# Two attention and feed-forward layers on one core: the opening's work in another order

## The chip, the cores and the metric

The kernel runs on one core of a Trainium2 chip. Its time is that of one launch on the device in microseconds (us), the median of several runs. The kernel before takes 946.16 us (three runs, 944.98 to 946.4).

## The reference

The input x is (8, 256, 256): 8 sequences of 256 positions with 256 features. ctx is of the same shape and gives keys and values to both attentions. Four residual steps follow one another, all in f32:

```
x = x + xattn0(layernorm(x), ctx)       # 16 heads of 16; biases; softmax, probabilities clipped at 1e-12
x = x + ffn0(layernorm(x))              # blockwise FP4 rounding of x and of the weights (16 values a block)
x = x + xattn1(layernorm(x), ctx, mask) # 16 heads of 64, a mask on the keys
x = x + ffn1(layernorm(x))              # 256 -> 1024 -> 256, piecewise linear GELU on a grid of 2^-8
```

`ffn0` quantises and dequantises w_gate, w_up (704 x 256) and w_down (256 x 704): of each block of 16 weights the largest magnitude over 6 is the scale, the scaled weights are rounded to the FP4 grid and multiplied by the scale again.

## The kernel before

The five engines have a program each, written out by hand, and wait for each other through semaphores. The positions are worked in 4 groups of 512 (2 sequences). Group 0 has an opening, then each group has a middle part (`fp4_and_layer1`); between two groups lies a crossing that ends the last layer of one and begins attention 0 of the next; after the last comes a closing. All eight PSUM banks (128 x 512 f32) are given out by lists of jobs: `jobs_layer0(with_last_layer)` lists which job takes which bank and in which turn, False for the opening and True for the crossings. A job may be written when the job before it in its bank is drained (`wait_free`), and be read when it is filled.

Attention 0 of a group goes like this. Keys ("k0", two chunks of 128 rows) and queries ("q0", two chunks) are products of 512 columns; ScalarE copies each key chunk out with its bias (`layer0_keys`, line 655) and each query chunk into two scaled halves (`layer0_query`, line 626). The normalised inputs are transposed on TensorE first (`transpose_xn`, line 1244) and copied out by ScalarE (`layer0_inputs`, line 550). The values ("v0", four tiles) go out through VectorE, which adds the bias (line 1029). Then 32 units (a head and a sequence each) run in 8 rounds of four: scores on TensorE (`layer0_scores`, line 1376), row maxima on VectorE (line 1043), exponentials on ScalarE (line 671), reciprocal and normalisation on VectorE (lines 1048 and 1051), transposes on TensorE (`layer0_transposes`, line 1251), copies by ScalarE (line 556), and the weighted sums on TensorE (`layer0_weighted`, line 1399). Rounds 0 to 3 read query chunk 0 and key chunk 0, rounds 4 to 7 the others. Among the rounds stand the key products of attention 1 (`layer1_key`, TensorE line 1236, ScalarE line 632).

In the opening the FP4 weights are prepared as well, in pieces: VectorE finds scales and scales a piece (`scale_piece`, lines 829 to 835), ScalarE makes its step sizes (`piece_steps`, line 664), VectorE rounds it (`round_piece`, lines 845 and 847, and 850 for piece 0), and GpSimd multiplies pieces 1 to 4 by their scales (line 470). `scale_piece(1)` waits for all the weight rows, w_down's among them. VectorE's order is: layer norm, `scale_piece(0)`, `query_masks`, `round_piece(0)`, `scale_piece(1)`, row maxima of round 0, the values' four additions, four normalisations, `round_piece(1)`, row maxima of round 1, and so on, unchanged by the edit. GpSimd meanwhile scales a bias (line 492), adds a bias to x (line 488) and makes the mask's biases (line 474).

ScalarE's order in the opening is a list of calls at the end of its program:

```
            layer0_keys(opening_pass)
            layer0_inputs(opening_pass)
            piece_steps(0)
            act.wait_ge(query_mask, 6)
            for c in range(KEY_CHUNKS):
                layer0_query(opening_pass, c)
            piece_steps(1)
```

Of the kernel before, what the change touches and what calls it, by code (L numbers as in the profile page):

```python
# [15 lines left out]
TILES = GROUP // P  # L16
# [28 lines left out]
ROUNDS0 = UNITS // 4  # L45
# [3 lines left out]
KEYS_AHEAD = 1  # L49
# [45 lines left out]
def jobs_layer0(with_last_layer):  # L95

    jobs = Jobs()
    for c in range(KEY_CHUNKS):
        jobs.add(("k0", c), c)
    if with_last_layer:  # L100
        for t in range(TILES):
            jobs.add(("v0", t), 4 + t)
    for h in range(HALVES):
        jobs.add(("xT0", h), h if with_last_layer else 2 + h)
    if with_last_layer:
        jobs_last_hidden(jobs)
    for c in range(KEY_CHUNKS):
        jobs.add(("q0", c), c)
    if with_last_layer:
        jobs_last_out(jobs)  # L110
        for m in range(KEYS_AHEAD):
            jobs.add(("k1", m), 5)
    else:
        for t in range(TILES):
            jobs.add(("v0", t), 4 + t)
    for i in range(UNITS):
        jobs.add(("s0", i), i % 4)
        jobs.add(("t0", i), 4 + i % 2)
    for w in range(WEIGHTED0):
        jobs.add(("pv0", w), 6)  # L120
    for r in range(1, ROUNDS0 + 1):
        if not with_last_layer or r > KEYS_AHEAD:
            jobs.add(("k1", r - 1), 7)
        if not with_last_layer and 0 <= r - WEIGHTS_FROM < WEIGHTS_AMONG_HEADS:
            jobs.add(("w", r - WEIGHTS_FROM), 7)
    for h in range(HALVES):
        jobs.add(("o0", h), h)
    return jobs
# [109 lines left out]
def xattn_ffn_twice(nc, x, ctxT, mask, wq0, bq0, wk0, bk0, wv0, bv0, wo0, wgate, wup, wdown,  # L238
# [23 lines left out]
    with ExitStack() as ctx:  # L262
# [255 lines left out]
        def _(act):  # L518
# [130 lines left out]
                    if m >= FC1 + AHEAD - KEY_CHUNKS:  # L649
                        layer0_query(at, m - (FC1 + AHEAD - KEY_CHUNKS))  # L650

            def layer0_keys(at):
                for c in range(KEY_CHUNKS):
                    act.wait_ge(*is_filled(at, ("k0", c)))
                    act.activation(k0[:, c, :], psum(at, ("k0", c))[:], ACT.Identity, bias=bk0_s[:, c:c + 1]).then_inc(drain(at, ("k0", c)), 1)

# [9 lines left out]
            def layer0_heads(at, units, with_weights):  # L666
# [11 lines left out]
                    act.activation(over_sum, psum(at, ("pv0", w))[:, SEQ:2 * SEQ], ACT.Identity, bias=two[:], scale=-1.0).then_inc(over_sum_ready, 1)  # L678

                for r in range(ROUNDS0 + 1):  # L680
                    if r >= 1:
                        first = 4 * (r - 1)
                        if with_weights or r > KEYS_AHEAD:
                            layer1_key(at, r - 1)
                        for i in (first, first + 1):
                            evacuate_probsT(at, 0, i)
                        if with_weights and r >= WEIGHTS_FROM:
                            evacuate_weights(at, r - WEIGHTS_FROM)
                        if r >= 3 and r % 2 == 1:
                            inverse_sum((r - 3) // 2)  # L690
                        for i in (first + 2, first + 3):
                            evacuate_probsT(at, 0, i)
                        if with_weights and r >= 2 and r % 2 == 0:
                            piece_steps(r // 2 + 1)
# [101 lines left out]
            pack(wk0_s, wk0_padded, wk0_loaded, wk0_packed)  # L796
            pack(wq0_s, wq0_padded, queries_loaded, wq0_packed)
            act.wait_ge(keys_loaded, 16 * 4)
            layer0_keys(opening_pass)
            layer0_inputs(opening_pass)  # L800
            piece_steps(0)
            act.wait_ge(query_mask, 6)
            for c in range(KEY_CHUNKS):
                layer0_query(opening_pass, c)
            piece_steps(1)
            act.wait_ge(consts_set, 6)
            layer0_heads(opening_pass, 0, True)
            act.wait_ge(rest_loaded, 16 * 5)
# [416 lines left out]
        def _(pe):  # L1225
# [137 lines left out]

            def layer0_scores(at, r):

                if r == 0:

                    for c in range(KEY_CHUNKS):
                        pe.wait_ge(*is_drained(at, ("q0", c)))
                for u in round_units0(r):  # L1370
                    wait_free(at, ("s0", u))
                for a in range(2):
# [45 lines left out]

            def layer0_heads(at, group, with_weights):

                for t in range(TILES):
                    pe.wait_ge(*is_drained(at, ("v0", t)))
                for r in range(1, ROUNDS0 + 2):
                    if r <= ROUNDS0 and (with_weights or r > KEYS_AHEAD):
                        layer1_key(at, r - 1)
                    if r > ROUNDS0:
                        if with_weights:
                            pe.wait_ge(wv1_loaded, 16)
                            pe.wait_ge(l1_loaded, 16 * 4)
                        values(middles[group], *VALUES_FIRST[0])  # L1430
                    if r >= 2:
                        layer0_weighted(at, r - 2)
                    if r <= ROUNDS0:
                        first = 4 * (r - 1)
                        layer0_transposes(at, group, (first, first + 1))
                        if r < ROUNDS0:
                            layer0_scores(at, r)
                        else:
                            if with_weights:
                                pe.wait_ge(rest_loaded, 16 * 5)  # L1440
# [125 lines left out]
                pe.matmul(bank[7][:], zeros[:, 0:P], zeros[:, 0:512], start=True, stop=True)  # L1566
            pe.wait_ge(wk0_packed, 1)
            pe.wait_ge(ctx_loaded, 16)
            layer0_keys(opening_pass, range(KEY_CHUNKS))
            pe.wait_ge(ident_loaded, 16)  # L1570
            for h in range(HALVES):
                pe.wait_ge(xn_ready, 2 * h + 2)
                transpose_xn(opening_pass, 0, h, xn0)
            pe.wait_ge(wq0_packed, 1)
            layer0_queries(opening_pass)
            pe.wait_ge(values_loaded, 16 * 2)
            layer0_scores(opening_pass, 0)
            for t in range(TILES):
                layer0_values(opening_pass, t)
            pe.wait_ge(wk1_loaded, 16)  # L1580
            layer0_heads(opening_pass, 0, True)
            for g in range(GROUPS - 1):
                fp4_and_layer1(middles[g], g, crossings[g])
# [72 lines left out]
```

## Time and profile before

| what | value |
|---|---|
| median of three runs | 946.16 us (944.98 to 946.4) |
| the profiled execution's own time | 946.27 us |
| its span | 944.5 us |
| TensorE (PE) busy | 901.0 us, 95% |
| VectorE (DVE) busy | 670.0 us, 71% |
| ScalarE (ACT) busy | 601.8 us, 64% |
| GpSimd (POOL) busy | 204.6 us, 22% |
| chain that ended last | PE 71%, DVE 14%, ACT 10%, issue 3% |

Times of the profile count from the start of its span. A busy TensorE is not one at its peak, as its matmuls overlap; an f32 matmul of the program appears as two records. Idle time in brackets is that of the engine just before a row, and the arrow names what ended it. The rows of one engine overlap slightly, since an instruction may start before the one ahead has ended.

### The profile page before, as it was taken

What the parts mean: (1) busy time and instruction counts of PE and PEld (TensorE: products, weight loads), DVE (VectorE), ACT (ScalarE), POOL (GpSimd) and SP (SyncE); (2) the same over time, 40 slices, a digit from 0 to 9 for tenths busy, and PEclk for the clock granted to TensorE, in tenths of its full rate; (3) what the DMA queues carried; (4) which work ended last, traced back from release to release, by engine and by line L of the source; (5) the groups of instructions that cost most, each with busy time, mean ns of one, the idle gap of its engine ahead of it and who ended that gap; (6) DMA issues with size and microseconds to landing.
All of it is one profiled execution on the core that took longest, in us unless ns stands there. A gap on an engine that the chain in (4) does not pass through costs nothing.

```text
span 944.5 us, 16084 instructions
## 1 busy us (share of the span) xinstructions
PE 901.0 (95%) x5546; PEld 592.5 (63%) x5546; DVE 670.0 (71%) x2179; ACT 601.8 (64%) x1671; POOL 204.6 (22%) x316
## 2 busy tenths in 40 slices
PE   6899999999999999999999999999999999999998
PEld 2555574767656565577665566567756655647686
DVE  4999872763889785475598978267478988727558
ACT  3788425972779643695369943399257984259835
POOL 3211001772000000476000000077400000028500
PEclk9999999999999999999999999999999999999999
DMA  9500100000000010000000010000000000000000
GB/s 295 201 1 2 28 0 23 2 1 1 1 1 24 1 28 23 1 1 2 0 1 8 18 28 1 23 1 1 1 1 1 18 7 1 0 1 2 1 1 23
DMA packets 14560, 18.35 MB, mean 19 GB/s; under 512 B 3088, under 2 KB 11664, under 8 KB 14480
## 3 DMA queue, kind: packets, MB, share of 16 engines
q1 hardware_dynamic: 12288, 15.40, 5.0%
q10 hardware_dynamic: 2064, 1.91, 0.7%
q8 instruction: 46, 0.75, 0.4%
q14 instruction: 34, 0.28, 0.1%
q0 software_dynamic: 128, 0.01, 0.0%
HBM read 15.21 MB, written 2.10 MB: 18 GB/s over the span
## 4 chain that ended last, share of the span: by engine, by line
PE 71%; DVE 14%; ACT 10%; issue 3%; POOL 1%; DVEq 0%; POOLq 0%
PE bank L1236 29%; PE bank L1251 9%; PE bank L1483 6%; PE bank L1559 6%; PE bank L1463 5%; PE bank L1342 4%; ACT ring L671 4%; PE bank L1399 4%; DVE row_max L1043 3%; PE bank L1376 3%; ACT ring L712 2%; ACT ring L556 1%; PE bank L1415 1%; PE bank L1529 1%; PE bank L1244 1%
## 5 line engine op out<-in xcount | busy, mean ns | idle before, releaser
L463 POOL TENSOR_TENSOR rstd<-var_eps,minus_half 128x2 f32<-128x2 f32 x32 | 23.4, 734 | 543.1 <-DVE var_eps L881 543.1
L556 ACT ACTIVATE ring<-bank 128x512 f32<-128x512 f32 x224 | 123.4, 611 | 17.4 <-PE bank L1251 16.0
L481 POOL TENSOR_TENSOR ring<-ring,row_inv 128x256 f32<-128x256 f32 x192 | 112.1, 612 | 101.9 <-DVE row_inv L1138 101.9
L1251 PE MATMUL bank<-ident_s,ring 128*128 128x128 f32 x768 | 105.1, 279 | 4.9 <-POOL ring L481 2.3
L1251 PEld LDWEIGHTS bank<-ident_s,ring 128*128 128x128 f32 x768 | 82.6, 141 | 39.5 <-issue 17.4
L712 ACT ACTIVATE ring<-ring,row_max 128x256 f32<-128x256 f32 x192 | 95.1, 496 | 17.3 <-DVE row_max L1131 17.3
L671 ACT ACTIVATE ring<-bank,row_max 128x256 f32<-128x256 f32 x192 | 88.4, 494 | 3.9 <-DVE row_max L1043 3.9
L1131 DVE CUSTOM_DVE_ANT_0 ring<-bank,maskbias 128x256 f32<-128x256 f32 x192 | 70.7, 420 | 23.4 <-issue 23.4
L1043 DVE TENSOR_REDUCE row_max<-bank 128x2 f32<-128x512 f32 x128 | 79.4, 683 | 5.6 <-PE bank L1376 4.9
L1236 PE MATMUL bank<-wgu_s,act_s 128*128 128x352 f32 x256 | 78.4, 459 | 0.0
L1236 PE MATMUL bank<-ctxT_s,wk_s 128*128 128x512 f32 x160 | 75.6, 596 | 0.7 <-DVE v L1029 0.7
L1236 PE MATMUL bank<-wv_s,ctxT_s 128*128 128x512 f32 (+1 forms) x192 | 75.2, 524 | 0.0
L1463 PE MATMUL bank<-big_v,big_k 64*128 64x256 f32 x512 | 63.9, 388 | 2.0 <-DVE row_max L1131 0.6
L1483 PE MATMUL bank<-ring,big_q 128*64 128x256 f32 x512 | 62.3, 385 | 1.6 <-ACT ring L556 1.6
L1236 PEld LDWEIGHTS bank<-wgu_s,act_s 128*128 128x128 f32 x256 | 47.7, 190 | 25.6 <-issue 1.9
L1051 DVE TENSOR_SCALAR ring<-ring,row_inv 128x256 f32<-128x256 f32 x192 | 60.0, 355 | 3.4
L1236 PE MATMUL bank<-act_s,wq_s 128*128 128x512 f32 x128 | 57.0, 598 | 3.1 <-issue 3.1
L1463 PEld LDWEIGHTS bank<-big_v,big_k 64*128 64x128 f32 x512 | 50.7, 186 | 14.2 <-issue 12.0
L1236 PE MATMUL bank<-act_s,w_s 128*128 128x512 f32 (+1 forms) x152 | 56.4, 528 | 1.3 <-ACT ring L550 1.3
L1559 PE MATMUL bank<-wo_s,big_c 128*128 128x256 f32 x256 | 56.5, 381 | 0.0
L1559 PEld LDWEIGHTS bank<-wo_s,big_c 128*128 128x128 f32 x256 | 48.3, 190 | 7.9 <-issue 1.5
L707 ACT ACTIVATE big_q<-bank 128x512 f32<-128x512 f32 x32 | 19.1, 597 | 51.8 <-PE bank L1236 51.5
(186 smaller groups left out, 1693.5 us busy)
## 6 DMA issues: line engine op xcount, KB each, us to landing
x_s<-x SPq DMA_DIRECT2D x4, 512.0 KB, 3.9
ctxT_s<-ctxT SPq DMA_DIRECT2D x4, 512.0 KB, 3.7
w_s<-w SPq DMA_DIRECT2D x2, 1024.0 KB, 16.3
out<-act_s SPq DMA_DIRECT2D x16, 128.0 KB, 1.7
wk_s<-wk SPq DMA_DIRECT2D x1, 1024.0 KB, 13.6
wv_s<-wv SPq DMA_DIRECT2D x1, 1024.0 KB, 14.8
wq_s<-wq SPq DMA_DIRECT2D x1, 1024.0 KB, 16.4
wo_s<-wo SPq DMA_DIRECT2D x1, 1024.0 KB, 16.6
```

Source lines behind the costliest of these rows:

```text
L481: ins = pool.tensor_tensor(probs1[i % PRING1][:, a, :], probs1[i % PRING1][:, a, :], row_inv[:, i, a:a + 1].to_broadcast([P, SEQ]), ALU.mult)
L556: act.activation(probsT[u % TRING][:, :, :].rearrange("p a q -> p (a q)"), psum(at, key)[:], ACT.Copy).then_inc(drain(at, key), 1)
L671: ins = act.activation(probs0[i % PRING0][:, a, :], psum(at, ("s0", i))[:, a * SEQ:(a + 1) * SEQ], ACT.Exp, bias=row_max[:, i, a:a + 1], a ...
L712: ins = act.activation(probs1[i % PRING1][:, a, :], probs1[i % PRING1][:, a, :], ACT.Exp, scale=-1.0, bias=row_max[:, i, a:a + 1], accum_o ...
L1043: dve.tensor_reduce(row_max[:, i, :], psum(at, ("s0", i))[:].rearrange("p (a k) -> p a k", a=2), AX_X, ALU.max, negate=True).then_inc(max0, 1)
L1051: ins = dve.tensor_scalar(probs0[u % PRING0][:, a, :], probs0[u % PRING0][:, a, :], row_inv[:, u, a:a + 1], CLIP, ALU.mult, ALU.max)
L1131: ins = dve.tensor_tensor_reduce(probs1[i % PRING1][:, a, :], psum(at, ("s1", i))[:, a * SEQ:(a + 1) * SEQ], maskbias[:, 2 * b + a, :], -1 ...
L1236: ins = pe.matmul(dst, lhsT, rhs, start=(n == 0), stop=(n == len(pairs) - 1))
L1251: ins = pe.transpose(psum(at, key)[:, c * SEQ + a * P:c * SEQ + (a + 1) * P], tile[:, a, c * P:(c + 1) * P], ident_s[:])
L1463: ins = pe.matmul(psum(at, key)[:, a * SEQ:(a + 1) * SEQ], q1[rows, p, b * SEQ + a * P:b * SEQ + (a + 1) * P], k1[rows, p, b * SEQ:(b + 1) ...
L1483: ins = pe.matmul(psum(at, key)[DK1 * j:DK1 * (j + 1), b * SEQ:(b + 1) * SEQ], v1[:, 2 * b + c, DK1 * head:DK1 * (head + 1)], probsT[u % T ...
L1559: ins = pe.matmul(psum(at, key)[:, 0:DM], c1[:, p, t * P:(t + 1) * P], wo1_s[:, p, :], start=(p == 0), stop=(p == PAIRS - 1))
```

## The change

Only the order of work and one bank are changed; every product, copy and transfer stays.

- `jobs_layer0`: in the opening the second query chunk goes to bank 7 and not to bank 1 (the crossings keep bank 1).
- ScalarE: the step sizes of piece 0 come first, before the key chunks; the inputs are copied out between key chunk 0 and key chunk 1; the step sizes of piece 1 move behind the exponentials of round 0; the copy of layer 1's key product 0 moves behind two of round 1's copies.
- TensorE: the inputs are transposed between the two key products; the scores of rounds 0 and 4 each wait for their own query chunk; layer 1's key product 0 moves from ahead of round 1's first transposes to behind round 1's scores, with the wait for its weights; the wait for the drained values moves to round 2.

```diff
     for c in range(KEY_CHUNKS):
-        jobs.add(("q0", c), c)
+        jobs.add(("q0", c), c if with_last_layer else 7 * c)
...
                 for r in range(ROUNDS0 + 1):
+                    if with_weights and r == 1:
+                        piece_steps(1)
                     if r >= 1:
                         first = 4 * (r - 1)
-                        if with_weights or r > KEYS_AHEAD:
+                        if r > 1:
                             layer1_key(at, r - 1)
                         for i in (first, first + 1):
                             evacuate_probsT(at, 0, i)
+                        if r == 1 and with_weights:
+                            layer1_key(at, r - 1)
...
             act.wait_ge(keys_loaded, 16 * 4)
-            layer0_keys(opening_pass)
+
+            piece_steps(0)
+            layer0_keys(opening_pass, [0])
             layer0_inputs(opening_pass)
-            piece_steps(0)
+            layer0_keys(opening_pass, [1])
             act.wait_ge(query_mask, 6)
             for c in range(KEY_CHUNKS):
                 layer0_query(opening_pass, c)
-            piece_steps(1)
...
             def layer0_scores(at, r):
 
-                if r == 0:
-
-                    for c in range(KEY_CHUNKS):
-                        pe.wait_ge(*is_drained(at, ("q0", c)))
+                if r % (ROUNDS0 // KEY_CHUNKS) == 0:
+
+                    pe.wait_ge(*is_drained(at, ("q0", r // (ROUNDS0 // KEY_CHUNKS))))
...
             def layer0_heads(at, group, with_weights):
 
-                for t in range(TILES):
-                    pe.wait_ge(*is_drained(at, ("v0", t)))
                 for r in range(1, ROUNDS0 + 2):
-                    if r <= ROUNDS0 and (with_weights or r > KEYS_AHEAD):
+                    if r <= ROUNDS0 and r > 1:
                         layer1_key(at, r - 1)
...
+                    if r == 2:
+                        for t in range(TILES):
+                            pe.wait_ge(*is_drained(at, ("v0", t)))
...
                             layer0_scores(at, r)
+                            if r == 1 and with_weights:
+                                pe.wait_ge(wk1_loaded, 16)
+                                layer1_key(at, r - 1)
...
-            layer0_keys(opening_pass, range(KEY_CHUNKS))
+            layer0_keys(opening_pass, [0])
             pe.wait_ge(ident_loaded, 16)
             for h in range(HALVES):
                 pe.wait_ge(xn_ready, 2 * h + 2)
                 transpose_xn(opening_pass, 0, h, xn0)
+            layer0_keys(opening_pass, [1])
...
-            pe.wait_ge(wk1_loaded, 16)
             layer0_heads(opening_pass, 0, True)
```

TensorE at the very start, from the first key product to the last query product, before (bank0 to bank7 are the PSUM banks, wk0_s and wq0_s the weights of keys and queries, res_a holds the normalised inputs and ring their transposes):

```order
L1236 MATMUL bank0<-ctxT_s,wk0_s 128x512 x2
L1236 MATMUL bank1<-ctxT_s,wk0_s 128x512 x2
L1244 MATMUL bank2<-ident_s,res_a 128x128 x4
L1244 MATMUL bank3<-ident_s,res_a 128x128 x4
L1236 MATMUL bank0<-ring,wq0_s 128x512 x2
L1236 MATMUL bank1<-ring,wq0_s 128x512 x2
```

and with the change:

```order
L1241 MATMUL bank0<-ctxT_s,wk0_s 128x512 x2
L1249 MATMUL bank2<-ident_s,res_a 128x128 x4
L1249 MATMUL bank3<-ident_s,res_a 128x128 x4
L1241 MATMUL bank1<-ctxT_s,wk0_s 128x512 x2
L1241 MATMUL bank0<-ring,wq0_s 128x512 x2
L1241 MATMUL bank7<-ring,wq0_s 128x512 x2
```

The transposes moved ahead of the second key chunk, and the second query chunk moved from bank 1 to bank 7.

TensorE from the first scores to the end of round 1, before (the scores have 128x256 and line 1376, the values wv_s, layer 1's key product wk_s, the probabilities' transposes ident_s and ring):

```order
L1376 MATMUL bank<-big_k 128x256 x8
L1236 MATMUL bank<-wv_s,ctxT_s 128x256 x8
L1236 MATMUL bank<-ctxT_s,wk_s 128x512 x2
L1251 MATMUL bank<-ident_s,ring 128x128 x8
L1376 MATMUL bank<-big_k 128x256 x8
L1251 MATMUL bank<-ident_s,ring 128x128 x8
```

and with the change:

```order
L1380 MATMUL bank<-big_k 128x256 x8
L1241 MATMUL bank<-wv_s,ctxT_s 128x256 x8
L1256 MATMUL bank<-ident_s,ring 128x128 x8
L1380 MATMUL bank<-big_k 128x256 x8
L1241 MATMUL bank<-ctxT_s,wk_s 128x512 x2
L1256 MATMUL bank<-ident_s,ring 128x128 x8
```

Layer 1's key product moved behind the first two units' transposes and the scores of round 1.

ScalarE from its first work on results to the exponentials of round 0, before (big_q<-act_s are the step sizes of a piece, ring<-bank2 and bank3 the inputs):

```order
L655 ACTIVATE big_k<-bank0,bk0_s 128x512
L655 ACTIVATE big_k<-bank1,bk0_s 128x512
L550 ACTIVATE ring<-bank2 128x2x256
L550 ACTIVATE ring<-bank3 128x2x256
L664 ACTIVATE big_q<-act_s 128x768
L626 ACTIVATE big_k<-bank0,query_bias,query_scale 128x512 x2
L626 ACTIVATE big_k<-bank1,query_bias,query_scale 128x512 x2
L664 ACTIVATE big_q<-act_s 128x768
L671 ACTIVATE ring,row_sum<-bank0,row_max 128x256 x2
```

and with the change:

```order
L664 ACTIVATE big_q<-act_s 128x768
L655 ACTIVATE big_k<-bank0,bk0_s 128x512
L550 ACTIVATE ring<-bank2 128x2x256
L550 ACTIVATE ring<-bank3 128x2x256
L655 ACTIVATE big_k<-bank1,bk0_s 128x512
L626 ACTIVATE big_k<-bank0,query_bias,query_scale 128x512 x2
L626 ACTIVATE big_k<-bank7,query_bias,query_scale 128x512 x2
L671 ACTIVATE ring,row_sum<-bank0,row_max 128x256 x2
```

The first piece's step sizes moved to the front, the second key chunk behind the inputs, and the second piece's step sizes left this stretch.

## Rows read from the trace of the kernel before

**Rows 1.** Stretch 40:50: us; busy PE, PEld, DVE, ACT, POOL; PEclk, DMA share, GB/s.

```profile
40.00:50.00 10.00, 8.48 (x85) 5.33 (x81) 9.72 (x22) 8.04 (x25) 2.77 (x1) 1.00 0.00 0
```

**Rows 2.** Chain of waits in order of time: start us, us, what.

```profile
23.71 0.35 issue
24.06 1.15 PE bank L1376 x16
25.20 3.67 PE bank L1236 x16
...
38.87 0.17 DVE row_inv L1048
```

**Rows 3.** Timeline of TensorE: start us, us, line, shape xcount [idle before <-releaser].

```profile
6.78 6.38 PE L1566 MATMUL bank<-v 128*128 128x512 f32 x8 [6.78 <-POOL two L453]
...
18.55 3.67 PE L1236 MATMUL bank<-ring,wq_s 128*128 128x512 f32 x8 [1.08 <-ACT ring L550]
...
29.57 1.95 PE L1236 MATMUL bank<-ctxT_s,wk_s 128*128 128x512 f32 x4 [0.71 <-DVE v L1029]
31.36 1.04 PE L1251 MATMUL bank<-ident_s,ring 128*128 128x128 f32 x8
32.33 1.15 PE L1376 MATMUL bank<-big_k 32*128 32x256 f32 x16
33.40 1.09 PE L1251 MATMUL bank<-ident_s,ring 128*128 128x128 f32 x8
...
47.55 1.15 PE L1376 MATMUL bank<-big_k 32*128 32x256 f32 x16
```

**Rows 4.** Timeline of ScalarE.

```profile
14.98 0.69 ACT L655 ACTIVATE big_k<-bank,bk_s 128x512 f32<-128x512 f32 x1 [3.15 <-PE bank L1236]
...
17.22 1.08 ACT L550 ACTIVATE ring<-bank 128x512 f32<-128x512 f32 x2
18.17 0.85 ACT L664 ACTIVATE big_q<-act_s 128x768 f32<-128x768 f32 x1
20.60 1.45 ACT L626 ACTIVATE big_k<-bank,query_bias,query_scale 128x512 f32<-128x512 f32 x2 [1.57 <-PE bank L1236]
...
34.10 1.08 ACT L556 ACTIVATE ring<-bank 128x512 f32<-128x512 f32 x2 [0.96 <-PE bank L1251]
35.07 0.48 ACT L671 ACTIVATE ring<-bank,row_max 128x256 f32<-128x256 f32 x1
```

**Rows 5.** Timeline of VectorE.

```profile
13.93 0.96 DVE L835 SCALAR_TENSOR_TENSOR act_s<-act_s,inv_scale 128x768 f32<-128x768 f32 x1
...
19.06 0.96 DVE L845 SCALAR_TENSOR_TENSOR act_s<-big_q,act_s 128x768 f32<-128x768 f32 x1 [3.20 <-ACT big_q L664]
...
22.11 0.95 DVE L829 TENSOR_REDUCE block_max<-act_s 128x48 f32<-128x768 f32 x1
...
25.27 2.48 DVE L1043 TENSOR_REDUCE row_max<-bank 128x2 f32<-128x512 f32 x4 [0.49 <-PE bank L1376]
...
29.23 0.15 DVE L1048 RECIPROCAL row_inv<-row_sum 128x2 f32<-128x2 f32 x1
...
32.13 0.95 DVE L845 SCALAR_TENSOR_TENSOR act_s<-big_q,act_s 128x768 f32<-128x768 f32 x1
...
44.75 1.43 DVE L1051 TENSOR_SCALAR ring<-ring,row_inv 128x256 f32<-128x256 f32 x2
...
46.29 0.61 DVE L1051 TENSOR_SCALAR ring<-ring,row_inv 128x256 f32<-128x256 f32 x2
```

**Rows 6.** The queue of SyncE (timeline), and DMA issues by line with KB and us to landing.

```profile
4.97 3.21 SPq L426 DMA_DIRECT2D big_c<-wdown  x1
...
big_c<-wdown SPq DMA_DIRECT2D x1, 704.0 KB, 14.9
```

**Rows 7.** Timeline of GpSimd.

```profile
21.22 0.88 POOL L492 TENSOR_SCALAR b_s<-b_s 128x8 f32<-128x8 f32 x1 [11.19 <-DMA wo_s<-wo]
...
43.01 2.77 POOL L474 TENSOR_SCALAR maskbias<-mask_s 128x1024 f32<-128x1024 uint8 x1 [7.35 <-DVE row_max L1043]
```

More of the change, by code:

```diff
@@ L650, in last_layer, with layer0_keys @@
                         layer0_query(at, m - (FC1 + AHEAD - KEY_CHUNKS))
-            def layer0_keys(at):
-                for c in range(KEY_CHUNKS):
+            def layer0_keys(at, chunks=range(KEY_CHUNKS)):
+                for c in chunks:
                     act.wait_ge(*is_filled(at, ("k0", c)))
@@ L1364, in layer0_scores @@
             def layer0_scores(at, r):
-                if r == 0:
-                    for c in range(KEY_CHUNKS):
-                        pe.wait_ge(*is_drained(at, ("q0", c)))
+                if r % (ROUNDS0 // KEY_CHUNKS) == 0:
+                    pe.wait_ge(*is_drained(at, ("q0", r // (ROUNDS0 // KEY_CHUNKS))))
                 for u in round_units0(r):
```

## The prediction

> **What bounds the kernel now.** I read the page's line of 40 slices and chain shares, then the table of stretches, then the chain of waits over the opening, and then the timelines of TensorE, ScalarE, VectorE, the queues and GpSimd there. The change alters the order of work in the first 35 us only, so the question is which engine ends that stretch and whether a gain there survives to 944 us.
>
> In the stretch 40 to 50 us VectorE is busy 9.72 of 10 us, TensorE 8.48 and ScalarE 8.04, and hardly any DMA is left [rows 1]. From there on nothing stands at an absolute time any more: engines wait for engines. A head start at the door of this stretch should therefore come out at the end of the kernel nearly whole. Before it, the chain runs from engine to engine [rows 2]. The second chunk of the queries is copied out, 0.35 us pass, the first scores start at 24.06; then v (3.67 us of matmuls); and later VectorE starts the eighth normalisation at 38.87, released by the exponentials of round 1. The timelines give the waits at each hand-over [rows 3 to 5].
>
> I call S0, S1 the scores of rounds 0 and 1, V the four v products, K1 the first key product of layer 1, T01 and T23 the transposes of the probabilities of units 0, 1 and of units 2, 3. "The piece" is a third of a weight matrix whose sizes ScalarE computes (line 664) between VectorE's scaling and rounding. The sum follows the path to ScalarE's exponentials of round 1, which start at 35.07 [rows 4].
>
> **Step 1, the first piece and the inputs.** VectorE has scaled piece 0 at 13.93 + 0.96 = 14.89 [rows 5]. ScalarE would take the first key chunk at 14.98 [rows 4], so it can take the piece at 14.92 without having lost anything. The piece costs 0.85, the first key chunk 0.69, the two input copies 1.08; each instruction starts some 0.1 before the one ahead ends (the inputs end at 17.22 + 1.08 = 18.30, the next starts at 18.17). So the inputs are out at 14.92 + 0.85 + 0.69 + 1.08 less two or three times 0.1, about 17.3, where they were out at 18.30. The second key chunk no longer stands ahead of them. TensorE started the queries 0.25 after that (18.55), having idled 1.08, that is, free since 17.47 [rows 3]. The same keys and transposes lie ahead of it, only in another order, so it starts the queries at 17.6: 0.95 earlier and almost without a gap.
>
> **Step 2, the first scores.** ScalarE began the query copy 2.05 after the queries' start (18.55 to 20.60) and needs 1.45 for the two halves of a chunk [rows 4]. S0 now waits for chunk 0 alone: 17.6 + 2.05 + 1.45 + 0.35 of hand-over [rows 2] = 21.45. Its bank waits do not bring the second chunk back, since that chunk lies in bank 7. TensorE itself has finished the queries at 17.6 + 3.67 = 21.3. I take 21.5 for S0, 2.55 earlier. The values' weights and bias, which S0 also waits for, were issued on ScalarE's queue ahead of the transfers that released GpSimd at 21.22 [rows 7], so they don't hold it.
>
> **Step 3, VectorE until the first normalisation.** Rounding of piece 0 starts about 15.9 (after the query masks) where it waited 3.20 for ScalarE and began at 19.06. It takes three steps of just over 0.96 (19.06 to 22.11 was 3.05), until 18.9. Then piece 1 waits for the last weight rows: the w_down transfer lands 14.9 after its issue at 4.97 [rows 6], at 19.9. Of the 3.2 us won, one is lost at once. Scaling takes from 22.11 to 24.78 (VectorE idled 0.49 before 25.27), 2.67, so it ends at 22.6. S0's first result comes 1.21 after its start (24.06 to 25.27), at 22.7: **the two arrive nearly together**. Row maxima, then V on TensorE: S0 1.14 and V 3.67 [rows 2] put the last v at 21.5 + 4.8 = 26.3, and the first normalisation 0.36 later (28.87 to 29.23), at 26.7. It was 29.23: still 2.55 earlier.
>
> **Step 4, round 1 on TensorE, where a part is given back.** Before, K1 (29.57) ran ahead of T01, hidden while VectorE normalised. Now TensorE has nothing between V and T01, and K1 stands behind S1. The four units take 2.90 (29.23 to 32.13), 0.73 each, and one alone about 0.8 with its reciprocal (0.15 and 0.62, a short gap between); the second is ready at 26.7 + 0.73 + 0.8 = 28.25 [rows 5]. Scores behind a pair of transposes that VectorE releases started 0.65 after the second unit was ready (46.29 + 0.61 = 46.90; S at 47.55) [rows 3, 5]. So S1 at 28.9, K1 1.07 later (32.33 to 33.40) at 29.95, T23 another 1.79 later (29.57 to 31.36) at 31.75. It was 33.40. **Here 2.55 shrink to 1.65**: K1's 1.79 are on the path, and only part of them is paid by the idle time and by T01 coming early. ScalarE copies T23 0.70 after its start and reaches the exponentials 0.97 after that: 33.42 for 35.07. The layer-1 key copy ahead of it is done in that time as before.
>
> **Step 5, what is hidden.** The sizes of piece 1 now run on ScalarE behind the exponentials of round 0, at 27.1 to 27.9, while T01 is still under way; VectorE wants them after the fourth normalisation, 26.7 + 2.9 = 29.6. If that cover went, up to 0.85 would be added. VectorE then rounds until 31.5, has its row maxima at 33.9, and waits for the exponentials again: the eighth normalisation at 38.87 - 1.65 = 37.2. In the three later passes the same rows of TensorE stand in the same order, with some satisfied waits moved; zero, since no engine is released by them; the bound is 0.35 us each way per pass, a whole hand-over [rows 2].
>
> **Sum:** -0.95 at the queries, -1.6 from the first scores not waiting for chunk 2, +0.9 from K1 = -1.65 us. The profiled execution took 946.27 (span 944.5), so 944.6 by it; the median of the runs is 946.16, so **944.5 us**. This is 0.17%, and about 0.2% (1.9 us) is what a measurement of this kernel can tell from no change.
>
> **A rule weighed.** GpSimd's table of mask biases ran from 43.01 for 2.77, and the pair of VectorE's scalings that started at 44.75 took 1.43 in place of 0.62 [rows 5, 7]: the two engines do block each other on SBUF operands. GpSimd's scaling of b1 starts at 21.22 and takes 0.88 [rows 7]; it now meets the last scaling step of piece 1 (21.6 to 22.6). The Trainium skill, "SBUF — State Buffer", section "Who interferes with whom", says that a VectorE instruction with two SBUF inputs and a GpSimd instruction that reads SBUF exclude each other, the later one waiting in full; by that rule this step would end at 23.1, use up the slack, and the sum would be about -1.4 in place of -1.65 us.
>
> **The rivals.**
> - *The whole 2.55 survive* (943.6 us, chance 0.12). This is so if VectorE and not TensorE's order sets round 1. For it: T01 comes 4.2 us earlier, a large reserve. Against: VectorE waited for the exponentials at 38.87 [rows 2], and step 4 has no gap in which K1 could hide.
> - *The w_down landing takes over* (945.3, chance 0.18). Slack at step 3 is only about 0.2 us, where before the scaling of piece 1 started 2.2 after the landing. Each further microsecond of that landing costs one; one late by 1.0 leaves 0.85, one late by 2 leaves nothing. For it: 14.9 us of a shared queue can vary, and the b1 scaling pulls the same way. Against: only one landing is seen.
> - *Slower: TensorE's clock falls in the new gap* (949.5, chance 0.04). After V TensorE idles from about 26.3 to 27.6, waiting for the first normalisation, where K1 used to stand. The warm-up matmuls took 6.38/8 = 0.80 each against 3.67/8 = 0.46 for the same shape later [rows 3], 1.2 against 2.4 GHz. If the clock fell in that gap, T01, S1, K1 and T23 (27.6 to 32.6, 5 us) would take up to 10: +5 - 1.65 = +3.3. It decides only if 1.3 us of idleness is enough; against it stand 1.84 us of idleness before S0 now (22.22 to 24.06), after which V's 16 half-width matmuls took 3.67/16 = 0.23 each, the fast level [rows 2], and the granted clock of 40 to 50 us is 1.00 [rows 1].
> - That the change doesn't do what it says is excluded by the order of rows, except that S0 still waits for four banks, of which none is late.
>
> **How the numbers follow.** Forecast -1.65 with chance 0.62; its own uncertainty of 0.4 us and a spread of the runs from 944.98 to 946.4 put about 0.24 of it beyond 1.9 us and 0.38 within. The survival of all of it adds 0.12 faster, the late landing 0.16 within and 0.02 slower, the clock 0.04 slower, and 0.04 for nothing named (0.01, 0.02, 0.01). This gives faster 0.37, same 0.56, slower 0.07. The range reaches from 2.55 plus 0.6 of run spread (943.0) to a landing that eats the gain (946.4); what is left out are the clock and larger surprises.
>
> **What would show it.** Right: the piece at 14.9 and queries at 17.6; S0 near 21.5; the scaling of piece 1 starting on the DMA at 19.9; the first normalisation near 26.7; S1 before K1, T23 near 31.75; exponentials of round 1 near 33.4; the eighth normalisation near 37.2, and everything later 1.65 earlier. Wrong: S0 released by a DMA or bank 1; row maxima released by nothing but VectorE's own late scaling; a granted clock below 1.00 after 26 us; or a shift at the first middle stage that differs from that at 35 us, which would mean that it is not carried.

## The result, and the profile after

| | before | after |
|---|---|---|
| median of 20 runs each | 946.2 us (944.85 to 947.86) | 944.76 us (943.92 to 945.96) |
| profiled execution, its own time | 946.27 us | 944.59 us |
| its span | 944.5 us | 942.8 us |

The ratio is 0.9982 with a 95% interval of [0.9976, 0.9989], so the change takes 0.18% off, 1.4 us by the medians and 1.7 by the two profiled executions. The forecast was 1.65 us less, at 944.5.

The chain of waits of the kernel after, over the opening (start, length, what); it answers to [rows 2]:

```profile
1.77 10.32 DMA act_s<-wgate
...
12.12 0.96 DVE block_max L834
...
14.88 0.84 ACT big_q L664
15.72 0.58 ACT big_k L655
16.30 0.98 ACT ring L550 x2
17.28 0.25 issue
17.53 3.67 PE bank L1241 x8
21.20 0.04 issue
21.23 1.15 PE bank L1380 x16
22.38 3.67 PE bank L1241 x16
...
28.65 1.08 PE bank L1380 x16
29.73 1.93 PE bank L1241 x4
```

Two things are to be seen. The chain now starts at the landing of the first weight rows, at 12.09, and runs through the scaling and the sizes of the piece, not through TensorE's warm-up. And S0 now follows the queries after 0.04 us of issue. Before, TensorE stood idle for 1.84 us between them, until ScalarE had copied the second query chunk and another 0.35 us of issue had passed. The row of the first scores before:

```profile
24.06 1.15 PE L1376 MATMUL bank<-big_k 32*128 32x256 f32 x16 [1.84 <-ACT big_k L626]
```

After, ScalarE has the first chunk out at 21.03 (19.58 + 1.45, below), while TensorE is busy with the queries until 21.20. S0 no longer waits for ScalarE, though by less than 0.2 us.

TensorE's timeline after (start, busy, line, shape, count, idle before and its releaser) answers to [rows 3]:

```profile
17.53 3.67 PE L1241 MATMUL bank<-ring,wq_s 128*128 128x512 f32 x8 [0.28 <-ACT ring L550]
21.23 1.15 PE L1380 MATMUL bank<-big_k 32*128 32x256 f32 x16
22.31 3.72 PE L1241 MATMUL bank<-wv_s,ctxT_s 128*128 128x256 f32 x16
27.27 1.38 PE L1256 MATMUL bank<-ident_s,ring 128*128 128x128 f32 x8 [1.24 <-DVE ring L1056]
28.58 1.15 PE L1380 MATMUL bank<-big_k 32*128 32x256 f32 x16
29.66 1.98 PE L1241 MATMUL bank<-ctxT_s,wk_s 128*128 128x512 f32 x4
31.48 1.04 PE L1256 MATMUL bank<-ident_s,ring 128*128 128x128 f32 x8
```

VectorE's timeline after, which answers to [rows 5]:

```profile
15.75 0.96 DVE L850 SCALAR_TENSOR_TENSOR act_s<-big_q,act_s 128x768 f32<-128x768 f32 x1
19.79 0.95 DVE L834 TENSOR_REDUCE block_max<-act_s 128x48 f32<-128x768 f32 x1 [1.10 <-DMA big_c<-wdown]
21.49 0.96 DVE L840 SCALAR_TENSOR_TENSOR act_s<-act_s,inv_scale 128x768 f32<-128x768 f32 x1
22.44 2.48 DVE L1048 TENSOR_REDUCE row_max<-bank 128x2 f32<-128x512 f32 x4
26.41 0.15 DVE L1053 RECIPROCAL row_inv<-row_sum 128x2 f32<-128x2 f32 x1
36.93 0.17 DVE L1053 RECIPROCAL row_inv<-row_sum 128x2 f32<-128x2 f32 x1
```

Timelines of ScalarE and of GpSimd after ([rows 4, 7]):

```profile
14.88 0.84 ACT L664 ACTIVATE big_q<-act_s 128x768 f32<-128x768 f32 x1 [2.61 <-DVE act_s L840]
...
19.58 1.45 ACT L626 ACTIVATE big_k<-bank,query_bias,query_scale 128x512 f32<-128x512 f32 x2 [1.60 <-PE bank L1241]
...
33.13 0.49 ACT L671 ACTIVATE ring<-bank,row_max 128x256 f32<-128x256 f32 x1
```

```profile
21.22 0.24 POOL L492 TENSOR_SCALAR b_s<-b_s 128x8 f32<-128x8 f32 x1 [11.13 <-DMA wo_s<-wo]
```

Row by row against before: queries 1.02 earlier (18.55 to 17.53), S0 2.83 (24.06 to 21.23), first normalisation 2.82 (29.23 to 26.41), T23 1.92 (33.40 to 31.48), exponentials of round 1 1.94, eighth normalisation 1.94 (38.87 to 36.93). The whole profile, though, is only 1.7 us shorter. The stretch 40 to 50 us says where the rest went. Its row after, then that of a second profile of the same kernel (experiment e0), both with the columns of [rows 1]:

```profile
40.00:50.00 10.00, 8.52 (x72) 5.50 (x71) 9.82 (x23) 7.42 (x24) 4.27 (x2) 0.83 0.01 2
```

```profile
40.00:50.00 10.00, 8.39 (x75) 4.53 (x73) 9.82 (x23) 8.73 (x29) 4.26 (x2) 1.00 0.01 2
```

The granted clock was 0.83 in the mean in the one and 1.00 in the other. TensorE's timelines there, after and in e0:

```profile
44.30 1.38 PE L1256 MATMUL bank<-ident_s,ring 128*128 128x128 f32 x8 [1.41 <-DVE ring L1056]
45.61 1.85 PE L1380 MATMUL bank<-big_k 32*128 32x256 f32 x16
```

```profile
44.16 1.38 PE L1256 MATMUL bank<-ident_s,ring 128*128 128x128 f32 x8 [1.41 <-DVE ring L1056]
45.47 1.15 PE L1380 MATMUL bank<-big_k 32*128 32x256 f32 x16
```

After the same idle time of 1.41 us, the same scores took 1.85 us in one execution and 1.15 in the other. The clock was at its lower level (1.2 GHz) from 45.91 to 49.32 us. VectorE is the busy engine there (9.82 of 10 us), so most of TensorE's loss is absorbed: the shift to before was 1.94 us ahead of the fall, and the output products that start at 97.27 before start at 95.76 after, 1.51 earlier. Some 0.43 us were lost to the clock in that one execution.

### The profile page after: what moved, and what is told of

Its sections match the earlier page's. It is cut to its first block, busy times and chain, and to the rows that moved or that the text cites. A ratio compares the mean times of both kernels' runs of the same rounds, so it can differ in the third digit from the quotient of the medians.

```text
span 942.8 us, 16081 instructions
## 1 busy us (share of the span) xinstructions
PE 902.5 (96%) x5546; PEld 593.5 (63%) x5546; DVE 670.2 (71%) x2179; ACT 601.6 (64%) x1671; POOL 204.0 (22%) x316
## 4 chain that ended last, share of the span: by engine, by line
PE 69%; DVE 16%; ACT 10%; issue 4%; DMA 1%; POOL 0%; SPq 0%; DVEq 0%; ACTq 0%
PE bank L1241 28%; PE bank L1256 9%; PE bank L1491 6%; PE bank L1567 6%; PE bank L1471 5%; PE bank L1347 4%; ACT ring L671 4%; PE bank L1403 4%; PE bank L1380 3%; DVE row_max L1048 3%; ACT ring L716 2%; ACT ring L556 1%; DMA act_s<-wgate 1%; PE bank L1537 1%; DVE block_max L834 1%
```

## The experiments

The theory under test is the prediction's own, with the hand-over corrected: the gain comes from S0 not waiting for the second query chunk, that gain is cut by K1 standing on the path, and what is left at 35 us is carried to the end. In all of them the base is the changed kernel unless another is named, and each ratio is to the kernel before, timed in the same set (medians 946.41 for e0 to e3, 946.55 for e4 to e7, 946.48 for the rest).

**e0: the changed kernel once more.** No edit.

> The changed kernel again, as the yardstick of this set. All theories: 0.9982 of the kernel before (-1.7 us). The one point left open is TensorE's clock, which fell to half for 3.4 us from 45.8 us in its first profile and took back 0.4 us: if that is part of the change, it is there again at the same place; if it is chance, the granted clock of 40 to 50 us is 1.00 and the shift at 60 us is 1.9 us and not 1.5.

944.42 us, ratio 0.9978 [0.9970, 0.9987]; no fall of the clock at 45 us, span 942.2. The fall belongs to an execution, not to the kernel.

Every run also has a mean granted clock. One fall of 3.41 us to half takes 3.41 / 2 / 943 = 0.0018 off it, so that 0.998 should stand for one such fall and 0.996 for two (an estimate). The 67 runs of the kernel before that were timed with the experiments sort by it: 946.04 to 946.67 us at 1.000 (28 runs), 947.08 to 948.33 at 0.998 (14), 948.02 to 948.18 at 0.996 (7). The other 18, at 0.999, lie mostly near 945. At 1.000 the median is 946.4 in this set, and that of e0's seven runs at 1.000 is 944.33 (944.10 to 944.47). Where no clock fell the change is therefore worth about 2.1 us, nearer to the shift of 1.94 at 37 us than to the 1.65 of the forecast.

**e1: K1 ahead of T01 again**, on TensorE and on ScalarE, everything else as changed.

```
...
 for r in range(1, ROUNDS0 + 2):
-    if r <= ROUNDS0 and r > 1:
+    if r == 1 and with_weights:
+        pe.wait_ge(wk1_loaded, 16)
+    if r <= ROUNDS0 and (with_weights or r > KEYS_AHEAD):
         layer1_key(at, r - 1)
...
             layer0_scores(at, r)
-            if r == 1 and with_weights:
-                pe.wait_ge(wk1_loaded, 16)
-                layer1_key(at, r - 1)
```

> The changed kernel with layer 1's first key product (K1) back ahead of round 1's first transposes on TensorE and ScalarE, all else as changed. Theory A (K1 stands on the path behind the scores of round 1 and gives back part of the gain): K1 starts at 26.6 when the last v is drained, the transposes of units 2 and 3 at 30.5 where they were at 31.48, the exponentials of round 1 at 32.2 where they were at 33.13: 0.9 us faster than the changed kernel, ratio to the kernel before 0.9972. Theory B (the gain is that of the first piece's sizes, and VectorE sets round 1, so K1's place does not matter): same as the changed kernel, 0.9982. Theory C (moving K1 was needed, because ahead of the transposes it delays them): slower than the changed kernel by up to 1 us, 0.9990.

943.3 us, ratio 0.9969 [0.9956, 0.9981]. TensorE's timeline of e1:

```profile
26.65 1.95 PE L1239 MATMUL bank<-ctxT_s,wk_s 128*128 128x512 f32 x4 [0.61 <-DVE v L1032]
28.44 1.04 PE L1254 MATMUL bank<-ident_s,ring 128*128 128x128 f32 x8
29.40 1.15 PE L1378 MATMUL bank<-big_k 32*128 32x256 f32 x16
30.48 1.09 PE L1254 MATMUL bank<-ident_s,ring 128*128 128x128 f32 x8
```

K1 now fills the gap that was empty after V. It pushes T01 from 27.27 to 28.44, but T23 comes 1.00 earlier (30.48 for 31.48), and the exponentials of round 1 start at 32.14 for 33.13. The shift to before was 2.94 us at 48 us, 2.95 at 72 and 3.08 at the end. So the place of K1 cost the change about 1 us (943.3 for 944.42 by the medians), and in this execution, whose mean clock was 1.000, the shift made in the opening is carried whole.

**e2: e1, and K1 in bank 6**, which is free at once, in place of bank 7, where it waits for the copy of v out of it (line 1034).

```
+    if not with_last_layer:
+        jobs.add(("k1", 0), 6)
     for w in range(WEIGHTED0):
         jobs.add(("pv0", w), 6)
     for r in range(1, ROUNDS0 + 1):
-        if not with_last_layer or r > KEYS_AHEAD:
+        if r > KEYS_AHEAD:
             jobs.add(("k1", r - 1), 7)
```

> As the kernel with K1 ahead, and K1 goes to PSUM bank 6, whose v tile is drained 0.6 us before that of bank 7, so that K1 follows the v products without the wait for the last v. Theory A: K1 at 26.0, transposes of units 2 and 3 at 29.9, exponentials at 31.9, by then limited by VectorE's row maxima: 1.2 us faster than the changed kernel, 0.9969, that is 0.3 better than K1 ahead in bank 7. Theory B: same as the changed kernel, 0.9982.

943.2 us, ratio 0.9965 [0.9953, 0.9978], **the lowest median of all**: 1.2 us below the changed kernel in the same set (944.42), 3.2 below the one before. TensorE's and ScalarE's timelines of e2:

```profile
25.76 1.95 PE L1241 MATMUL bank<-ctxT_s,wk_s 128*128 128x512 f32 x4
27.55 1.04 PE L1256 MATMUL bank<-ident_s,ring 128*128 128x128 f32 x8
```

```profile
31.58 0.47 ACT L673 ACTIVATE ring<-bank,row_max 128x256 f32<-128x256 f32 x1 [0.21 <-DVE row_max L1048]
```

K1 follows V without idle time, and the exponentials are now released by VectorE's row maxima: round 1 has passed from TensorE to VectorE. They start 0.56 us earlier than in e1 (31.58 for 32.14), but S0 was already 0.31 earlier in this execution (20.93 for 21.24). Against e1 the difference of 0.1 us by the medians is within the intervals.

**e3: K1 at the end of the heads**, ahead of the last output product, so that it is off round 1 altogether.

```
...
                 values(middles[group], *VALUES_FIRST[1])
+                if with_weights:
+                    layer1_key(at, 0)
                 layer0_out(at, 1)
```

> K1 leaves the rounds altogether and is done at the end of the opening's heads, ahead of the last output product, where TensorE waits for VectorE. Theory A: transposes of units 2 and 3 start at 29.7, right behind the scores of round 1; the exponentials of round 1 start when VectorE has the first row maxima, 31.9 to 32.0, 1.2 us before the changed kernel's 33.13: 0.9969, the same as with K1 ahead in bank 6, since both are then bound by VectorE. The end of the opening hides K1's 1.8 us. Theory B: same as the changed kernel, 0.9982. If K1 is not hidden at the end: 0.6 us slower than the changed kernel.

943.73 us, ratio 0.9972 [0.9961, 0.9983]. The exponentials start at 32.03, and 3.00 us of shift stand at 72 us, as in e1. But of VectorE's shift only 2.23 are left at 95.43 (97.66 before). TensorE's, ScalarE's and VectorE's timelines of e3 there:

```profile
92.37 1.88 PE L1243 MATMUL bank<-ctxT_s,wk_s 128*128 128x512 f32 x4
94.27 1.99 PE L1421 MATMUL bank<-wo_s,big_c 128*128 128x256 f32 x8
```

```profile
94.29 0.60 ACT L634 ACTIVATE big_v<-bank 128x512 f32<-128x512 f32 x1 [3.13 <-PE bank L1243]
94.78 0.62 ACT L730 ACTIVATE ring<-act_s 128x512 f32<-128x512 f32 x1
```

```profile
95.43 0.69 DVE L852 SCALAR_TENSOR_TENSOR act_s<-ring,act_s 128x512 f32<-128x512 f32 x1 [1.22 <-ACT ring L730]
```

I had put K1 there as hidden, since TensorE idled 1.73 us ahead of this output product. On TensorE it nearly was. But its copy on ScalarE waits for it, ScalarE's FP4 step (L730) is queued behind that copy, and VectorE waited 1.22 us for that step where it waits 0.44 in the changed kernel. My expectation missed by what is queued behind a wait, not by the wait.

**e4: S0 waits for both query chunks**, as before, and chunk 1 is back in bank 1.

```
-        jobs.add(("q0", c), c if with_last_layer else 7 * c)
+        jobs.add(("q0", c), c)
...
-                if r % (ROUNDS0 // KEY_CHUNKS) == 0:
-
-                    pe.wait_ge(*is_drained(at, ("q0", r // (ROUNDS0 // KEY_CHUNKS))))
+                if r == 0:
+                    for c in range(KEY_CHUNKS):
+                        pe.wait_ge(*is_drained(at, ("q0", c)))
```

> The changed kernel with the second query chunk in bank 1 again and the first scores waiting for both chunks. Theory A (the split of the chunks is the largest term, 1.6 to 1.8 us): the first scores start at 23.0 where they were at 21.23, the first normalisation at 28.2, and with K1 still behind the scores the exponentials of round 1 start at 34.9: 1.8 us slower than the changed kernel, 0.9998 to 1.0000 of the kernel before, so the other parts of the change are worth nothing together. Theory B (the gain is the first piece's sizes): same as the changed kernel, 0.9980.

946.22 us, ratio 1.0001 [0.9992, 1.0010]: without this part the change gains nothing. TensorE's timeline of e4:

```profile
23.00 1.15 PE L1380 MATMUL bank<-big_k 32*128 32x256 f32 x16 [1.84 <-ACT big_k L626]
24.07 5.41 PE L1241 MATMUL bank<-wv_s,ctxT_s 128*128 128x256 f32 x16
```

S0 is back behind 1.84 us of idle time, 1.77 later than after. V took 5.41 here and 3.72 after: the clock was at its lower level from 24.37 to 27.78 in this execution. Its own time was 947.78; of the eleven runs eight lie at 946.02 to 946.31 and three at 947.63 to 947.78. The 1.5 us between the groups is near the 1.69 that V lost. Only one has a profile, but the mean clock of a second (947.75) is 0.998 as well, which points to the same. That of the third (947.63) is 0.999, like that of three of the eight low runs, so what held it up is open.

**e5: the piece behind the inputs** (ScalarE: key chunk 0, inputs, piece 0, key chunk 1).

```
-            piece_steps(0)
             layer0_keys(opening_pass, [0])
             layer0_inputs(opening_pass)
+            piece_steps(0)
             layer0_keys(opening_pass, [1])
```

> The changed kernel with the first piece's sizes behind the inputs' copies and no longer ahead of the first key chunk. Theory A (the sizes are early enough only just: they now start at 16.5, the scaling of piece 1 at 20.4 and not 19.8, the row maxima at 23.1 and not 22.4, the first normalisation at 27.05 and not 26.4, although the first scores come 0.3 earlier): 0.6 us slower than the changed kernel, 0.9986. Theory B (the sizes carry the gain): likewise slower, but by what VectorE loses at the piece, 1.6 us. Theory D (ScalarE's work for TensorE is the only path): 0.3 us faster than the changed kernel.

946.26 us, ratio 0.9993 [0.9984, 1.0002]. The interval takes in the expected 0.9986, but the rows were not as expected: in this execution TensorE's warm-up was over early and the keys began at 11.84 (12.78 after), so everything ran ahead of my numbers, and the first normalisation stood at 25.81, not 27.05. Then TensorE waited 2.10 us for it, and the clock fell again (26.94 to 30.35). TensorE's timeline of e5:

```profile
26.67 1.84 PE L1256 MATMUL bank<-ident_s,ring 128*128 128x128 f32 x8 [2.10 <-DVE ring L1056]
28.44 2.06 PE L1380 MATMUL bank<-big_k 32*128 32x256 f32 x16
```

T01 took 1.84 for 1.38, S1 2.06 for 1.15. The mean clocks of the runs say that such falls are the rule with this edit: nine of its eleven runs are at 0.997 or 0.998, where e7, in the same set, has one of eleven. The two runs at 1.000 took 945.08 and 945.15, 0.3 to 0.4 above e7's median of 944.79. So most of the 1.5 us by which e5's median is above e7's goes with the falls, and 0.3 to 0.4 with the piece's place. One of the nine (945.15) was no slower than those two, so the sorting is not clean.

**e6: the kernel before with piece 0 first** on ScalarE, and nothing else.

```
+            piece_steps(0)
             layer0_keys(opening_pass)
             layer0_inputs(opening_pass)
-            piece_steps(0)
```

> The kernel before with one edit of the change: the first piece's sizes ahead of the key chunks. Theory A: VectorE rounds piece 0 at 15.9 instead of 19.06, scales piece 1 from 19.8, and then waits for the first scores, which stay at 24.06: no difference, 1.0000. Theory B: most of the gain, 0.998 to 0.999.

946.36 us, ratio 1.0000 [0.9991, 1.0009]. VectorE's timeline of e6:

```profile
24.68 2.49 DVE L1043 TENSOR_REDUCE row_max<-bank 128x2 f32<-128x512 f32 x4 [2.25 <-PE bank L1376]
```

VectorE is early and idles 2.25 us for the scores: the piece alone, which brings VectorE about 3 us, is worth nothing while S0 is late.

**e7: w_down on a semaphore of its own**, so that the scaling of piece 1 doesn't wait for it.

```
...
-                    dve.wait_ge(rows_loaded, 16 * 5)
+                    dve.wait_ge(rows_loaded, 16 * 4)
+                if n == len(weight_pieces) - KC:
+                    dve.wait_ge(down_loaded, 16)
```

> The changed kernel with a semaphore of its own for w_down, so that piece 1 no longer waits for that transfer (the pieces of w_down do). Theory A (the landing and the first scores arrive together, so taking one away leaves the other): scaling of piece 1 from 18.7 to 21.4, VectorE then idle about 1 us until the first scores' result at 22.4; the first normalisation stays within 0.1 of 26.4, same as the changed kernel, 0.9980. If the landing had been the bound: up to 1 us faster, 0.997.

944.79 us, ratio 0.9982 [0.9973, 0.9991], no different from the change. The scaling of piece 1 starts at 18.89 for 19.79, the first normalisation at 26.49 for 26.41. The landing isn't on the path; TensorE is.

**e8 and e8b: piece 1 held until the layer-1 key weights land**, in the changed kernel and in the kernel before, to see what a late landing costs each.

```
                     dve.wait_ge(rows_loaded, 16 * 5)
+                    dve.wait_ge(wk1_loaded, 16)
```

> The changed kernel with the scaling of piece 1 held until the weights wk1 have landed (23.5 in the profile before), as if the w_down landing came 3.7 us later. Theory A (VectorE has almost no slack there, and K1 behind the scores adds its 1.8 us where VectorE sets round 1): scaling 23.6 to 26.3, first normalisation at 30.3, scores of round 1 at 32.5, transposes of units 2 and 3 at 35.3, exponentials of round 1 at 37.0: 3.8 us slower than the changed kernel and 1.9 us slower than the kernel before, 1.0020. If the slack were as large as before (2.3 us): 1.5 us slower than the changed kernel, 0.9996.

> The kernel before with the same hold. Theory A: scaling starts 1.5 later than at 22.11, row maxima 1.0 later, the first normalisation at 30.3 as in the changed kernel, but K1 is hidden ahead of the transposes: exponentials of round 1 at 35.8, 0.8 us slower than the kernel before, 1.0008. So the changed order is then the slower of the two by 1.1 to 1.2 us.

Changed: 950.89 us, ratio 1.0044 [1.0031, 1.0058], where 1.0020 was expected. Before: 947.44, 1.0011 [1.0002, 1.0020], as expected. The same hold costs the old order 1 us and the new one 6. TensorE's timeline of e8, and its row of 30 to 40 us:

```profile
31.10 1.97 PE L1257 MATMUL bank<-ident_s,ring 128*128 128x128 f32 x8 [4.98 <-DVE ring L1057]
33.00 2.09 PE L1381 MATMUL bank<-big_k 32*128 32x256 f32 x16
35.02 2.86 PE L1242 MATMUL bank<-ctxT_s,wk_s 128*128 128x512 f32 x4
37.72 1.04 PE L1257 MATMUL bank<-ident_s,ring 128*128 128x128 f32 x8
```

```profile
30.00:40.00 10.00, 8.90 (x40) 5.43 (x40) 7.39 (x19) 5.06 (x15) 1.49 (x1) 0.66 0.63 223
```

The first normalisation came at 30.24, 3.8 later than after, as the hold should make it. But from T01's start to T23's took 6.62 us, 4.21 after (27.27 to 31.48): the granted clock was at its lower level from 30.00 to 36.82, with T01, S1 and most of K1 in it. This is the slower rival of the prediction, behind 4.98 us of idle time, and it cost 2.4 us where the rival put up to 5. The two together, 3.8 and 2.4, are the 6 us. All five runs of e8 have mean clocks of 0.995 to 0.997. In e8b K1 stood in that gap (at 30.62) and nothing fell there; the clock fell earlier, from 24.59 to 28.01, behind the idle time of 1.84 before S0.

**e10: e2 with e5's edit**, to price the piece's place where K1 is out of the way.

> K1 ahead in bank 6 together with the first piece's sizes behind the inputs. It tells why the sizes behind the inputs lost 0.1%. Theory E (TensorE's clock fell in the idle time between v and the first transposes, 2.10 us there against 1.24 in the changed kernel, and cost up to 1.7 us; VectorE itself lost nothing): K1 fills that time, no fall of the clock in the opening, and the time is that of K1 ahead in bank 6 or up to 0.3 us better, 0.9962 to 0.9965. Theory A as it was put for that run (VectorE is late by 0.6 us at piece 1): 0.6 us slower than K1 ahead in bank 6, 0.9971.

943.68 us, ratio 0.9971 [0.9960, 0.9982], at the value of the theory by which VectorE is late then. The keys began at 13.22; the scaling of piece 1 started at 20.68, past the landing, and the first normalisation at 26.97. K1 waits 0.92 us for VectorE to copy v out of its bank (line 1034), since VectorE comes late to that. The piece ahead of the keys is worth about 0.5 us (943.68 to 943.2), with intervals that overlap. That is near the 0.3 to 0.4 that e5's runs at 1.000 show.

**e11: e2 with w_down apart, and the first weight rows ahead of ctx** on the queue, since the path now starts at their landing.

```
...
             load_group(0)
-            load_ctx(0)
...
.then_inc(first_rows_loaded, 16)
+            load_ctx(0)
```

> A candidate for the best version: K1 ahead in bank 6, w_down with its own semaphore, and the first weight rows loaded ahead of ctx on SyncE's queue. The path of the changed kernel starts at the landing of those rows (12.1): if they land near 9, VectorE scales piece 0 from 10.9, right after the layer norm, the sizes are done before the first key chunk is there, the queries start when TensorE is free (17.2 for 17.5), and nothing waits for w_down: 0.3 us better than K1 ahead in bank 6, 0.9962. If ctx, now behind 384 KB more, lands after 12.8, the keys are late instead and it is slower than K1 ahead in bank 6 by as much as ctx is late.

943.27 us, ratio 0.9966 [0.9954, 0.9979]: nothing over e2, a miss. TensorE's timeline of e11:

```profile
14.13 1.96 PE L1244 MATMUL bank<-ctxT_s,wk_s 128*128 128x512 f32 x4 [1.81 <-DMA ctxT_s<-ctxT]
```

The sizes of the piece started at 13.25, 1.6 earlier, but the keys waited 1.81 us for ctx, and S0 came at 22.15 for 20.93. This execution was the slowest of the five (944.38), but the median agrees: on the shared queue one landing was traded for another that was as critical.

## Why the prediction was right, and where a step was off

- **Step 1** (piece at 14.92, queries at 17.6): 14.88 and 17.53. In e6 the piece alone gave nothing. That the inputs' place is what brings TensorE's queries forward is read from the rows; no run has it alone.
- **Step 2** (S0 at 21.5) is the term that was mis-sized. I added 2.05, 1.45 and 0.35 to the queries' start and took ScalarE as the releaser. It had the first chunk out (21.03) before TensorE was through with the queries (21.20), so no hand-over of 0.35 stands on the path: S0 starts at 21.23. Of the 0.27 us to the forecast, 0.15 are this, 0.07 the queries' earlier start and 0.05 the rounding from 21.45 to 21.5. The gain here is 2.83, not 2.55. e4 shows that without the chunk split nothing of the gain is left. The split alone, in the kernel before, was not run. An estimate from its rows: VectorE was through with piece 1 at 24.78 and began the row maxima at 25.27, after idling 0.49 [rows 5], so an earlier S0 alone could have brought them forward by 0.5 us at most. The split and the earlier piece seem to need each other.
- **Step 3** (landing at 19.9, maxima at 22.7, first normalisation at 26.7): 19.79, 22.44, 26.41. The near tie was real: VectorE went from the scaling to the maxima without idle time, S0's first result being due at 21.23 + 1.21 = 22.44. e7 shows that the landing alone isn't the bound.
- **Step 4** (2.55 shrink by 0.9 because K1 is on the path): 2.83 shrink to 1.92 at T23. e1 gives 1.0 of it back. The rival by which all of the gain survives was thereby wrong for this kernel, and would have been right with K1 in its old place.
- **Step 5** (the rest hidden, the shift carried): the eighth normalisation came at 36.93 for 37.2. e1 shows a shift carried whole; in the profile after 0.43 of 1.94 went to a fall of the clock at 45 us, which the prediction did not have. This nearly cancelled the 0.3 of step 2: that the sum of -1.65 met a profile 1.7 shorter is in part luck. Where nothing fell (e0) the profile was 2.2 shorter (944.06 for 946.27), and the runs at a mean clock of 1.000 differ by 2.1.
- **The rule weighed.** After, GpSimd's scaling of b1 took 0.24 and was over at 21.46, before VectorE's two-input step began at 21.49; before, it took 0.88 beside such a step, in e4 0.69, in e5 0.60 and in e3 1.01, each time ending some 0.1 us after that step's end. So where the two meet the later one waits, as the Trainium skill says ("SBUF — State Buffer", "Who interferes with whom"). Each time here GpSimd was the later one; in the pair at 44.75 [rows 5, 7] it was VectorE. After, the two did not meet, and the -1.4 us did not come about.
- **The rival of the clock** named the right mechanism at the wrong place. The gap of 1.24 us after V passed without a fall in every profile with that gap (after, e0, e3, e4, e7). With the gap at 2.10 us (e5) and at 4.98 (e8) it came. The evidence that the prediction put against it, 1.84 us of idleness before S0 without a fall, was that of one execution: in e4 and e8b the clock fell behind the same 1.84.

Open: why the same idle time is followed by a fall in one execution and not in another. The mean clocks say that falls make the slow end of the runs of the kernel before, up to 948.33, and that two falls in a run came there in 7 of 67 and in the changed kernel in none of 31; one or two came about as often in both (21 of 67, 9 of 31). The fast end, near 945, is not explained by falls. An early end of the warm-up would fit it, as in e6's profile (945.67), but no profile of the kernel before itself shows such a run.

## What to carry to other kernels

When a change moves work off a wait, look for what used to lie hidden in that wait: here K1 filled a gap at no cost, and moving it behind the scores gave back a third of the gain. A wait for all of a result where a part would do can hide what every other step has won: without its removal the rest of the change gave nothing (e4), nor did the early piece alone (e6). A step placed in an idle stretch of one engine still makes the engine that copies its result wait, with all that is queued behind (e3).

## What the runs showed of the hardware

- TensorE's granted clock fell to its lower level for 3.41 us behind short idle times in four profiles: 1.41 us (after), 1.84 (e4, e8b) and 2.10 (e5), and for 6.83 us in and after one of 4.98 (e8). The same 1.41 in e0, 1.57 in e2 and the same 1.84 in the kernel before and in e6 were followed by no fall. No threshold can be drawn from these.
- The warm-up ended at different times. With the same eight warm-up matmuls from 6.78 us on, the clock rose at 9.87 us (e5) to 12.99 (e3), and the first keys started at 11.84 to 13.39 where they did not wait for a transfer. The order before passes this on (keys at 12.30 in e6 and 12.37 in e8b, S0 at 23.47 and 23.43, 0.6 earlier than in the kernel before); the changed one doesn't (keys at 12.18 in e7, queries at 17.61), since its path starts at a landing.
- GpSimd's operation on 128x8 elements took 0.24 us alone and 0.35 (e0) to 1.01 (e3) where it started during a VectorE instruction with two SBUF operands, which itself stayed at 0.96. The other way round, VectorE's pair of scalings that started during GpSimd's long operation took 1.43 for 0.62 [rows 5, 7].
